# Routed rows written one by one and summed at the end, in place of an accumulating scatter

## The diff under test

- A pair's weighted row is written plainly to a row of its own in `pair_rows` (six planes of 1,024 rows); slots that aren't the visit's go to spare rows. Scatters wait for no other scatter; only a `ys` buffer, of which there are eight now, waits for its last one.
- The tables need no zeroing; `token_rows` has no row of zeros.
- The second id product is gone. The first keeps the six ranks apart in PSUM (48 columns each). DVE makes from it the gather ids, and, times `slot_hot`, summed along the diagonal, the scatter ids: 16 visits first, the other 63 after.
- `visit_hot` is `slot_hot` read along its diagonal; tiles and slots are stored in reversed order.
- The second to fourth quarter of the weights are asked for after the scatter ids.
- tanh(gate) is put into the combine weights. At the end six planes are loaded (two transfers of 768 KB for each quarter of X), GpSimd adds the first four in pairs, DVE adds the four results to X.

```diff
-NXG, NW, NY, NACC = 7, 3, 6, 2
+NXG, NW, NY = 7, 3, 8
...
-        routed_sum = [nc.dram_tensor(f"routed_sum{k}", (T + P, D), F32, kind="Internal").ap() for k in range(NACC)]
+        pair_rows = nc.dram_tensor("pair_rows", (K1 * T + NY * SLOTS, D), F32, kind="Internal").ap()
...
-            sp.wait_ge(rows_ready, 1)
-            sp.wait_ge(hot_ready, 1)
+            sp.wait_ge(slots_ready, 1)
+            sp.wait_ge(scatter_ready, 2)
             load_quarter(1)
...
-            for k in range(NACC):
-                sp.wait_ge(added[k], tiles_added(k, NV - 1 - (NV - 1 - k) % NACC))
+            for k in range(NY):
+                sp.wait_ge(placed[k], visits_placed(k, NV))
             for q in range(B // 2):
-                for k in range(NACC):
-                    sp.dma_start(acc_in[k][:, 2 * q:2 * q + 2, :],
-                                 routed_sum[k][2 * q * S:(2 * q + 2) * S].rearrange("(b s) d -> s b d", b=2)).then_inc(acc_loaded[q], 16)
+                for b in range(2):
+                    sp.dma_start(pair_in[:, q, :, b * D:(b + 1) * D],
+                                 pair_rows[0:K1 * T].rearrange("(k b s) d -> b s k d", k=K1, b=B)[2 * q + b]).then_inc(pairs_loaded[q], 16)
...
             def scatter(j):
-                k = j % NACC
+                c = NV - 1 - j
                 pool.wait_ge(ys_ready, j + 1)
-                if j >= NACC:
-                    pool.wait_ge(added[k], tiles_added(k, j - NACC))
-                pool.indirect_dma_start(routed_sum[k], bass.IndirectOffsetOnAxis(ap=scatter_ids[:, j:j + 1], axis=0), ys[j % NY], None,
-                                        bounds_check=T + P - 1, oob_is_err=True, compute_op=ALU.add).then_inc(added[k], 16)
+                pool.indirect_dma_start(pair_rows, bass.IndirectOffsetOnAxis(ap=scatter_ids[:, c:c + 1], axis=0), ys[j % NY], None,
+                                        bounds_check=K1 * T + NY * SLOTS - 1, oob_is_err=True).then_inc(placed[j % NY], 16)
...
+            for q in range(B // 2):
+                pool.wait_ge(pairs_loaded[q], 32)
+                for k in range(0, K1 - 2, 2):
+                    pool.tensor_tensor(pair_in[:, q, k], pair_in[:, q, k], pair_in[:, q, k + 1], ALU.add).then_inc(pairs_added, 1)
...
-                    act.wait_ge(added[(j - NY) % NACC], tiles_added((j - NY) % NACC, j - NY))
+                    act.wait_ge(placed[j % NY], 16 * (j // NY))
...
+            def visit_rows(v0, v1):
+                c0, c1 = NV - v1, NV - v0
+                diagonal = owned_row[:, c0:c1, 0:1].rearrange("p c o -> p (c o)")
+                diagonal = bass.AP(diagonal.tensor, diagonal.offset, [*diagonal.ap, [E1 + 1, E1]])
+                link(dve.tensor_reduce(visit_row[:, c0:c1], diagonal, AX.X, ALU.add))
+                link(dve.scalar_tensor_tensor(out=spare_ids[:, c0:c1], in0=visit_row[:, c0:c1], scalar=0.0, in1=spare_rows[:, c0:c1],
+                                              op0=ALU.is_equal, op1=ALU.mult))
+                dve.scalar_tensor_tensor(out=scatter_ids[:, c0:c1], in0=visit_row[:, c0:c1], scalar=-1.0, in1=spare_ids[:, c0:c1],
                                          op0=ALU.add, op1=ALU.add).then_inc(scatter_ready, 1)
...
             gather_tokens()
+            slot_rows()
+            owners()
             for p in range(B // 2):
                 add_pair(p, L[1]["yT_ready"], 3, 8, ROWS_BANK[p])
-            scatter_tokens()
-            owners()
...
             for p in range(B // 2):
                 rows = X[:, 2 * p:2 * p + 2, :].rearrange("p b d -> p (b d)")
-                dve.wait_ge(acc_loaded[p], 16 * NACC)
-                for k in range(NACC):
-                    dve.wait_ge(x_new, 8 + p + 1 if k == 0 else 12 + NACC * p + k)
-                    dve.scalar_tensor_tensor(out=rows, in0=acc_in[k][:, 2 * p:2 * p + 2, :].rearrange("p b d -> p (b d)"),
-                                             scalar=tgates[:, 3:4], in1=rows, op0=ALU.mult, op1=ALU.add).then_inc(x_new, 1)
+                dve.wait_ge(pairs_loaded[p], 32)
+                for n, k in enumerate((4, 5, 0, 2)):
+                    dve.wait_ge(x_new, 8 + p + 1 if n == 0 else 12 + 4 * p + n)
+                    if k < 4:
+                        dve.wait_ge(pairs_added, 2 * p + k // 2 + 1)
+                    dve.tensor_tensor(rows, rows, pair_in[:, p, k], ALU.add).then_inc(x_new, 1)
```

More of the change, by code:

```diff
@@ L68 @@
 ROW = D + E1
-NXG, NW, NY, NACC = 7, 3, 6, 2
+NXG, NW, NY = 7, 3, 8
 AHEAD = 3
+SPAN = NV + E1 - 1
+FIRST_VISITS = 16
 CODE = 32 * SLOTS
@@ L112, in build @@
         ones_row = sb("ones_row", [P, E1])
-        zeros = sb("zeros", [P, D])
         token_id = sb("token_id", [P, B])
-        own = sb("own", [P, 2])
+        own = sb("own", [P, 1])
         unit_steps = sb("unit_steps", [P, E1])
@@ L198, in build @@
         rank_steps = carve(mem, place, SLOTS, PG, dt=BF16)
-        hotW, tokW, hotV, tokV = [], [], [], []
+        hotW, tokW = [], []
         for _ in range(GROUPS_B):
@@ L203, in build @@
             tokW.append(carve(mem, same, NTILE, PG, dt=F16))
[L204 to L209, removed]
+        tile_steps = carve(mem, place, NTILE, PG, dt=BF16)
         after_slot = carve(mem, place, NTILE, E1 + 1, dt=BF16)
+        pick_rows = carve(mem, place, K1, NTILE)
+        picked_row = carve(mem, place, K1, NTILE)
+        spare_rows = carve(mem, place, NV + 1)
+        owned_row = carve(mem, place, SPAN, E1)
         assert place[0] <= KBD_WORDS, place
         place = [0]
-        acc_in = [carve(mem, place, B, D) for _ in range(NACC)]
+        pair_in = carve(mem, place, B // 2, K1, 2 * D)
+        assert place[0] <= QUARTERS * quarter
         place = [KBD_WORDS + router_words - KT * T]
@@ L223, in build @@
         place = [KBD_WORDS + router_top]
-        visit_hot = carve(mem, place, NV, E1, dt=BF16)
+        slot_hot = carve(mem, place, SPAN, E1, dt=BF16)
         assert place[0] <= KBD_WORDS + ARENA
-        place = [QUARTERS * quarter]
-        slot_hot = carve(mem, place, NTILE, E1, dt=BF16)
-        assert place[0] <= KBD_WORDS + router_words - KT * T
         place = [0]
@@ L236, in build @@
         hs = [carve(V_words, place, M1) for _ in range(2)]
-        pair_code, pair_tile, pair_rank, pair_expert = (carve(V_words, place, PAIRS, dt=U32) for _ in range(4))
-        tile_bf, rank_bf, expert_bf, visit_bf = (carve(V_words, place, PAIRS, dt=BF16) for _ in range(4))
+        pair_code, pair_tile, pair_rank = (carve(V_words, place, PAIRS, dt=U32) for _ in range(3))
+        tile_bf, rank_bf = (carve(V_words, place, PAIRS, dt=BF16) for _ in range(2))
         gather_ids = carve(V_words, place, NTILE, dt=U32)
         scatter_ids = carve(V_words, place, NV, dt=U32)
-        spare_ids = carve(V_words, place, NV)
+        spare_ids, visit_row = (carve(V_words, place, NV) for _ in range(2))
+        slot_token, slot_row = (carve(V_words, place, NTILE) for _ in range(2))
         sel = carve(V_words, place, B, E1, dt=BF16)
@@ L253, in build @@
         slot_pos, top_codes = sb("slot_pos", [P, NTILE]), sb("top_codes", [P, B, 8])
-        slot_weight = sb("slot_weight", [P, NV + E1 - 1])
+        slot_weight = sb("slot_weight", [P, SPAN])
         weight = [sb(f"weight{k}", [P, 1]) for k in range(2)]
@@ L297, in build @@
         xs_ready = sem("xs_ready")
[L298 to L301, removed]
+        owners_ready, tokens_read = sem("owners_ready"), sem("tokens_read")
+        gather_ready, scatter_ready, expert_ready = (sem(n) for n in ("gather_ready", "scatter_ready", "expert_ready"))
+        rows_kept, comb_kept = sem("rows_kept"), sem("comb_kept")
         xg_in = [sem(f"xg_in{k}") for k in range(NXG)]
@@ L306, in build @@
                              "y2_done", "ys_ready", "weight_ready", "slot_weighed"))
-        added = [sem(f"added{k}") for k in range(NACC)]
+        placed = [sem(f"placed{k}") for k in range(NY)]
         quarter_in = [sem(f"quarter_in{k}") for k in range(QUARTERS)]
-        acc_loaded = [sem(f"acc_loaded{q}") for q in range(B // 2)]
+        pairs_loaded = [sem(f"pairs_loaded{q}") for q in range(B // 2)]
+        pairs_added = sem("pairs_added")
         comb_dram = nc.dram_tensor("comb_rows0", (EXPERTS[0], T), F32, kind="Internal").ap()
-        token_rows = nc.dram_tensor("token_rows", (T + 1, ROW), F32, kind="Internal").ap()
-        routed_sum = [nc.dram_tensor(f"routed_sum{k}", (T + P, D), F32, kind="Internal").ap() for k in range(NACC)]
+        token_rows = nc.dram_tensor("token_rows", (T, ROW), F32, kind="Internal").ap()
+        pair_rows = nc.dram_tensor("pair_rows", (K1 * T + NY * SLOTS, D), F32, kind="Internal").ap()
         lag_dram = nc.dram_tensor("lag_rows_dram", (A_HEADS, P + D), F32, kind="Internal").ap()
@@ L327, in build, with visits_placed @@
         ROWS_BANK = [4, 6, 5, 7]
-        def tiles_added(k, j):
-            return 16 * (j // NACC + 1)
+        def visits_placed(k, n):
+            return 16 * len(range(k, n, NY))
         def out_bank(b):
```

(126 more changed lines are left out.)

18 lines of the change are left out of this document (4 added, 14 removed).

## The computation

```python
combine = jnp.zeros((T, E)).at[jnp.arange(T)[:, None], topk_idx].add(topk_w)   # 6 of 32 a token
g = jnp.einsum('th,ehm->etm', xf, gate_w)
u = jnp.einsum('th,ehm->etm', xf, up_w)
eo = jnp.einsum('etm,emh->eth', jax.nn.silu(g) * u, down_w)                     # h = 256, m = 176
routed = jnp.einsum('te,eth->th', combine, eo)
...
x = x + jnp.tanh(g_ffn[1]) * (routed + shared)
```

## Baseline

| what | before |
| --- | --- |
| time, median of 3 | 607.56 us (606.16 to 611.0) |
| the profiled execution | 607.81 us, span 605.9 us |
| busy in the span: PE / DVE / ACT / POOL | 517.2 / 355.8 / 202.9 / 252.3 us |
| first gather, first scatter, last scatter issued | 331.78, 355.21, 588.89 us |
| last gather issued | 493.48 us |
| DMA in 355:365, 365:375, 375:385, 385:395 us | 281, 270, 261, 241 GB/s |
| all of L534, the scatters | x79, mean 1580 ns of GpSimd |

### Its profile

How to read it: one execution, slowest core, us unless ns; L and a number is a source line. 1 busy time by engine, 2 the same in 40 slices (tenths; PEclk the granted TensorE clock), 3 DMA queues, 4 the chain that set the end, 5 groups by cost and what they waited for, 6 DMA issues and landing times. The chain is left out here.

```text
span 605.9 us, 9442 instructions
## 1 busy us (share of the span) xinstructions
PE 517.2 (85%) x2332; PEld 360.8 (60%) x2332; DVE 355.8 (59%) x1055; ACT 202.9 (33%) x425; POOL 252.3 (42%) x191
## 2 busy tenths in 40 slices
PE   5999569999999699999898597789899899999910
PEld 1544248788886377778677464555455466676700
DVE  6799984565666978788599543333333344444403
ACT  0200036334333455555526033223333333333300
POOL 4377901000000000032231536678788876656670
PEclk9899979999999999999797599889999999999965
DMA  7321330143311000001530599967666767667747
GB/s 237 100 51 50 129 114 8 45 168 107 110 61 53 0 2 0 1 26 37 146 88 5 160 288 271 256 129 152 136 139 144 136 146 127 129 124 135 134 65 216
DMA packets 69495, 67.03 MB, mean 111 GB/s; under 512 B 6480, under 2 KB 64577, under 8 KB 69321
## 3 DMA queue, kind: packets, MB, share of 16 engines
q1 hardware_dynamic: 53705, 46.04, 25.9%
q0 software_dynamic: 13680, 17.44, 18.0%
q10 hardware_dynamic: 2064, 3.01, 1.5%
HBM read 51.47 MB, written 15.00 MB: 110 GB/s over the span
## 5 line engine op out<-in xcount | busy, mean ns | idle before, releaser
L534 POOL DMA_INDIRECT routed_sum<-mem,V_words x79 | 124.9, 1580 | 64.9 <-ACT mem L782 25.4
L1641 PE MATMUL psum<-mem 128*128 x316 | 115.3, 489 | 7.3 <-DVE mem L1093 6.7
L512 POOL TENSOR_TENSOR w_lo<-w_raw,w_hi 128x512 fp32r<-128x512 f32 (+1 forms) x13 | 13.9, 1088 | 184.3 <-ACT w_hi L624 158.1
L1641 PEld LDWEIGHTS psum<-mem 128*128 128x128 f32 x316 | 57.7, 196 | 43.3 <-issue 24.9
L1660 PE MATMUL psum<-mem,V_words 88*128 88x256 f32 x316 | 82.4, 383 | 0.8 <-issue 0.4
L526 POOL DMA_INDIRECT xh<-token_rows,V_words x48 | 52.0, 1083 | 28.1 <-issue 11.6
L1093 DVE COPY mem<-x_all 128x256 f32 x79 | 24.7, 313 | 58.4 <-PE psum L1641 29.9
L782 ACT ACTIVATE mem<-psum,weight 128x256 f32<-128x256 f32 x79 | 37.4, 473 | 62.3 <-PE psum L1660 58.3
L1660 PEld LDWEIGHTS psum<-mem,V_words 88*128 88x128 f32 x316 | 54.1, 191 | 6.1 <-issue 1.0
L1397 PE MATMUL psum<-xT_hi,w_hi 128*128 128x512 f32 x120 | 49.1, 409 | 4.4 <-DVE mem L1120 2.9
L775 ACT ACTIVATE V_words<-psum 128x176 f32<-128x176 f32 x79 | 25.0, 317 | 77.4 <-PE psum L1641 77.4
(11 more groups left out here) (206 smaller groups left out, 949.9 us busy)
## 6 DMA issues: line engine op xcount, KB each, us to landing
mem<-in_w_dram SPq DMA_DIRECT2D x79, 176.0 KB
mem<-in_w_dram SPq DMA_DIRECT2D x44, 256.0 KB, 5.4
w_raw<-in_w_dram SPq DMA_DIRECT2D x13, 384.0 KB, 3.0
mem<-comb_rows SPq DMA_DIRECT2D x8, 512.0 KB, 3.6
routed_sum<-zeros SPq DMA_DIRECT2D x2, 1152.0 KB
mem<-lag_rows_dram SPq DMA_DIRECT2D x16, 128.0 KB, 2.9
mem<-routed_sum SPq DMA_DIRECT2D x8, 256.0 KB, 4.5
routed_sum<-mem,V_words POOLq DMA_INDIRECT x79, 4.1
```

The costliest lines, as they stand in the source:

```text
L534: pool.indirect_dma_start(routed_sum[k], bass.IndirectOffsetOnAxis(ap=scatter_ids[:, j:j + 1], axis=0), ys[j % NY], None, bounds_check=T + ...
L1641: mm = pe.matmul(bank[GU_BANK[j % 2]][:, 0:2 * M1].rearrange("p (n m) -> p n m", n=2), xs[j % 2][:, c, :], wq_units[:, bass.ds(u + c * QE, ...
```

## On the chip

Faster: a run takes 1.4% less time than it did.

The changed kernel takes 600.58 us (median of 4, 599.63 to 601.29) against 609.28 us for the kernel before in the runs beside it; the ratio is 0.9862, 95% interval 0.9819 to 0.9905. It is faster by 8.7 us, 1.4%. The profiled execution took 601.29 us, span 599.6 us.

A forecast was written before the change was run, and what follows sets the result against it. It took the visits as bound by the DMA up to about 400 us, then GpSimd's issuing to 496, then the last 37 scatters; minus 29 for the visits plus 15 at the end made minus 14: 593 us, range 579 to 604.

The forecast's parts named there:

- A plain scatter costs GpSimd what an adding one does: Visits: likeliest case, GpSimd's 3.26 us a visit stay, so the last gather goes out at about 484 us.
- The other case: Visits: a plain scatter costs GpSimd only a gather's 1.06 us, and the time falls further, to about 583 us.
- Minus 5 in the prologue, 5 to 6 in the first stretch: Before and in early visits: x copied at about 340 instead of 345 us; dropped scatter waits give 5 to 6.
- The forecast's slower case: First stretch bound by late weights, six planes landing at 200 GB/s: about 622 us; chance of slower 0.08.
- TensorE, eight visits ahead instead of six: After the last gather: TensorE does some 32 visits at 2.3 us, ending near 559 us.
- The last landing: End of the visits: the last row lands near 564 us instead of 593, minus 29.
- The end: After the visits: loading six megabytes instead of two, plus 14; four additions instead of two, plus 1.5.
- The 5 to 6 us for the waits of the first stretch: Early visits: no waits between scatters saves 5 to 6 us, not more, as weights still come through the DMA.

## Looking back

### Why the prediction was right in its direction and too large

The change made the kernel 8 to 9 us faster, 609.28 to 600.58 us with a ratio of 0.9862 (0.9819 to 0.9905). The main cause is GpSimd's own time in a scatter: without the addition it fell from 1.59 to 1.03 us, a visit with a gather from 3.26 to 2.68 us, and the stretch from the 24th to the 48th and last gather from 78.7 to 64.5 us. With the addition put back into the scatters, and no waits between them, that stretch took 78.4 us and the kernel 620.77 us. The second gain lies behind the last gather, 95.4 to 86.4 us: adding scatters that wait for each other's landing have become plain ones that don't. With the addition alone put back this stretch took 87.0 us and with the waits alone 86.9, so it took both, or the six buffers for results where there are eight now; no run parts these. Against both gains stand an end of 29.2 instead of 13.2 us, where six planes are loaded and added in place of two tables, and a first stretch, up to the 24th gather, that lost what the earlier start of the visits had won.

The forecast was 593 us in 579 to 604. The direction came true, the range held it, the gain was forecast as 14 us and was about 8.7. That the range held it is in good part luck. The forecast rested on a plain scatter that costs GpSimd what an adding one does, and the kernel that comes nearest to this case, with the addition put back and no waits, took 620.77 us: outside the range, and slower than the 608.88 us of the kernel before beside it. A gain that was not in the sum, some 14 us of GpSimd's time in one stretch alone, paid for terms that were counted and didn't come.

- **"A plain scatter costs GpSimd what an adding one does" was wrong**, and it was called the likeliest case. It costs 1.03 us. The other case, a plain scatter at the 1.06 us of a gather, had been named, with 583 us. The row that bore on it was there: a gather, an indirect transfer of 128 rows without addition, took 1.06 us beside the scatter's 1.59. The difference was the addition and not the direction of the transfer: put back into the same scatter, it made 1.59 us again.
- **"Minus 5 in the prologue, 5 to 6 in the first stretch" was wrong in its second half.** The prologue, the making of the ids ahead of the visits, came true: x was copied for the first visit at 340.27 instead of 345.23 us. But the stretch from the first to the 24th gather grew from 83.0 to 85.2 us. The forecast's slower case had the mechanism: the second quarter of the weights was asked for at 354.55 instead of 343.72, the DMA carried 60 and 130 GB/s where it had carried 167 and 284, and the down weights of the fourth visit, behind 13 pieces in the same engine's order of requests, stopped TensorE for 11.5 us. I had named this for the slower side and yet kept the gain in the sum. With only this request put forward the stretch took 76.4 us and the kernel 593.25 us, 7.3 us less.
- **"TensorE, eight visits ahead instead of six" was wrong.** The buffers for results don't set how far it is ahead while there are gathers. The tile of visit j + 3 is transposed before visit j goes on, and gather j + 7 is issued just before scatter j, so TensorE should be held at the gathers; that is read from the code, and the runs agree with it. From the last gather on 86.4 us were needed, and 87.0 with the addition put back, where I had counted on some 80: at 2.27 us a visit that is 38 visits still to do and not 32. What was won there, 9.0 us, came with the waits for adding scatters to land.
- **The last landing** was forecast at 564 and came at 570.35, so minus 22.4 instead of minus 29, by the three steps above: GpSimd gave more, the first stretch took back more, and TensorE was no further ahead.
- **The end** was forecast as plus 15.5 and is plus 16.0, but its two terms were off in opposite ways. The six planes took 20.8 us from the first issue to the last landing where 22 was forecast, since they came at 345 to 350 GB/s instead of 310. After the last landing it is 5.7 us to the last addition's end instead of 3.0, since those of VectorE's additions that start while GpSimd adds take 1.64 to 1.76 us, and the others 0.70. With all additions on VectorE each took 0.69 us, and the kernel 598.28 us. The Trainium skill's page "SBUF — State Buffer", section "Who interferes with whom", states that a DVE instruction with two SBUF inputs contends with a GpSimd instruction that reads SBUF, and that DMA doesn't contend with an engine; these runs agree in both, with 0.69 us beside a load at 350 GB/s and 1.64 and more beside GpSimd.
- **The 5 to 6 us for the waits of the first stretch** are in part open. With the waits put back on plain scatters the stretch took 89.1 us instead of 85.2, in the slowest of five executions, and the kernel 603.15 us, 2.6 more, with overlapping intervals. So the trace gives them some 4 us there and the times less. That is for plain scatters behind late weights; no run shows what the waits of adding ones cost with the weights early.

### What to carry to other kernels

The addition in an indirect transfer cost the engine that issues it, too, 0.56 us of 1.59 here, and not only the DMA; where that engine binds each step, compare it with a plain one of the same size in the same trace. Work that is taken off a loop and put behind it, where nothing runs beside it, stands on the path in full: here 16 of 22 us went back there. When a table is made later, look at every load that waits for it, and at every load that stands behind that one on the same engine.

### What the runs showed that was not expected

- Adding or plain, 128 rows of 1 KB: 1.59 against 1.03 us of GpSimd beside gathers, 1.55 against 0.98 without. By the profiles GpSimd's queue moved 17.44 MB in every kernel: in 13,680 packets and 18.0% of the engines' span before (18.8% with the addition put back), in 6,096 packets and 9.2% in the changed kernel.
- The last scatter landed after 3.83 us with the addition and after 2.45 without; with the addition and no waits, 3.71.
- An addition of 128 x 512 takes VectorE 0.70 us alone, and a GpSimd subtraction of the same size takes 1.28 us elsewhere in the kernel. With both engines adding at the end they take 1.64 to 1.76 and 1.26 to 1.76 us. VectorE's first addition started 0.05 us before GpSimd's first and still took 0.69 us; the GpSimd one beside it took 1.76. Sharing the additions out between the two engines won nothing: VectorE alone did all 24 in time.
- After TensorE's stop of 11.5 us the next four down products took 2.05 us instead of 1.03, and the granted clock from 373.45 to 375.50 us is 0.50: 1.2 instead of 2.4 GHz. The four before the stop had taken 1.91 us at 0.50 too.
- Six megabytes in rows of 1 KB came mostly at 345 to 350 GB/s, where two megabytes came at about 310.
